# The order of one ScalarE copy and one exponential in a 16-head cross attention

### What does this kernel compute?

```python
q = (lat @ Wq).reshape(b, q_len, HEADS, DIM_HEAD).transpose(0, 2, 1, 3)   # lat: 4 x 256 x 128, 16 heads of 64
kv_input = jnp.concatenate([x, lat], axis=1)                              # 512 keys
k = (kv_input @ Wk)...; v = (kv_input @ Wv)...
sim = jnp.einsum('bhqd,bhfd->bhqf', q * SCALE, k)
sim = sim - jnp.max(sim, axis=-1, keepdims=True)
sim = jnp.where(kv_mask, sim, -jnp.inf)
out = jnp.einsum('bhqf,bhfd->bhqd', softmax(sim), v)
return out.transpose(0, 2, 1, 3).reshape(b, q_len, INNER) @ Wo
```

### What was edited?

The closure `high` that copies the queries' high half (and the other jobs of place "c") is no longer called after both exponentials of the first key tile, but between them: after `full`, before `hi`. Jobs "c" of the kinds "ao" and "lat" copy nothing on ScalarE in `high`, apart from the one "lat" job of step 3.

```diff
-            def exps(it, p, r):
+            def exps(it, p, r, between=None):
...
                 act.activation(full, src, ACT.Exp, scale=DH2 ** -0.5, bias=bias)
+                if between:
+                    between()
                 act.activation(hi, src, ACT.Exp, scale=DH2 ** -0.5, bias=bias).then_inc(s.c_exp_done, 1)
 
             def step(it, t):
                 jobs = c_jobs(t)
-                exps(it, t, 0)
-                if "c" in jobs:
-                    high(it, (t, "c"), jobs["c"])
+                exps(it, t, 0, (lambda: high(it, (t, "c"), jobs["c"])) if "c" in jobs else None)
                 exps(it, t, 1)
```

### What does the profiler show before the change?

The page is one execution under the profiler, slowest core; times in us unless marked ns, Lnnn a source line. Parts: engine busy times, 40 slices in busy tenths (PEclk is TensorE's granted clock), DMA queues, the critical chain, the costliest instruction groups (busy, mean ns, idle before and its releaser), DMA issues.

```text
span 763.7 us, 15577 instructions
## 1 busy us (share of the span) xinstructions
PE 594.1 (78%) x5721; PEld 392.3 (51%) x5721; DVE 573.0 (75%) x1043; ACT 326.3 (43%) x565; POOL 414.3 (54%) x349
## 2 busy tenths in 40 slices
PE   5399756798469558837137889999999997699997
PEld 5277522354244335425123456666676675467676
DVE  4837899659959987996967676676677666578885
ACT  2433200231132133114015478778868867356551
POOL 5424254417636653769574556656656657256561
PEclk9999977769769959967559899999999999989998
DMA  6311100000000000003210000000000000000000
GB/s 189 90 34 29 55 1 0 0 1 2 0 2 0 0 0 0 0 0 110 83 28 0 2 2 2 2 2 2 2 2 2 3 1 2 1 1 0 0 0 28
DMA packets 14163, 12.95 MB, mean 17 GB/s; under 512 B 3120, under 2 KB 11936, under 8 KB 14112
## 3 DMA queue, kind: packets, MB, share of 16 engines
q1 hardware_dynamic: 14112, 12.25, 5.7%
HBM read 11.72 MB, written 0.52 MB: 16 GB/s over the span
## 4 chain that ended last, share of the span: by engine, by line
PE 50%; DVE 30%; issue 8%; POOL 6%; ACT 5%; DMA 1%; DVEq 1%; POOLq 0%; SPq 0%; ACTq 0%; PEld 0%
DVE work L717 5%; PE banks L1034 4%; PE banks L1720 4%; DVE work L775 4%; PE banks L1045 3%; DVE nmax L1258 3%; PE banks L465 3%; PE banks L1063 2%; PE banks L1430 2%; PE banks L1431 2%; PE banks L1071 2%; PE banks L1432 2%; PE banks L467 2%; PE banks L1065 2%; PE banks L1064 2%
## 5 line engine op out<-in xcount | busy, mean ns | idle before, releaser
L1369 POOL TENSOR_TENSOR attn<-work,attn 128x512 f16<-128x512 f32 (+1 forms) x96 | 141.9, 1480 | 96.3 <-ACT attn L1166 96.2
L717 DVE TENSOR_TENSOR work<-banks,gatev 128x512 f32<-128x512 f32 x120 | 79.4, 684 | 16.9 <-PE banks L467 16.6
L1258 DVE TENSOR_REDUCE nmax<-banks 128x2 bf16<-128x1024 f32 x64 | 78.0, 1219 | 3.6 <-PE banks L1019 1.6
L1477 POOL TENSOR_SCALAR work<-work 128x512 f16<-128x512 f32 x64 | 53.0, 851 | 37.4 <-ACT work L1409 34.9
L465 PE MATMUL banks<-weights,xbTh 128*128 128x512 f16 x120 | 50.3, 419 | 28.5 <-DVE work L717 26.8
L1415 DVE TENSOR_TENSOR work<-work 128x512 f16<-128x512 f32 x64 | 57.1, 949 | 13.1 <-POOL work L1477 13.1
L845 POOL TENSOR_TENSOR work<-work 128x512 f32<-128x512 f32 x24 | 30.4, 1269 | 64.7 <-DVE work L717 62.6
L1165 ACT ACTIVATE work<-banks,maskbias 128x512 f32<-128x512 f32 x64 | 44.2, 691 | 46.9 <-PE banks L1045 46.9
L1720 PE MATMUL banks<-ident,work 128*128 128x128 f32 x276 | 51.6, 324 | 8.5 <-DVE work L1920 3.0
L490 PE MATMUL banks<-attn 64*128 64x256 f16 x64 | 20.5, 335 | 48.3 <-ACT work L631 39.2
L1063 PE MATMUL banks<-work,attn 128*128 128x65 f16 x512 | 49.9, 193 | 7.0 <-DVE nmax L1258 4.4
(11 more groups left out here) (275 smaller groups left out, 1882.6 us busy)
## 6 DMA issues: line engine op xcount, KB each, us to landing
stage<-in_L_ffn_w SPq DMA_DIRECT2D x8, 512.0 KB, 3.8
stage<-in_L_ffn_Wkv SPq DMA_DIRECT2D x4, 640.0 KB, 3.9
stage<-in_L_ffn_Wq SPq DMA_DIRECT2D x2, 640.0 KB, 4.5
xt<-in_x SPq DMA_DIRECT2D x1, 512.0 KB, 4.3
ct<-in_ctx SPq DMA_DIRECT2D x1, 512.0 KB, 5.9
wo<-in_L_xattn_Wo SPq DMA_DIRECT2D x1, 512.0 KB
stage<-in_L_xattn_Wv SPq DMA_DIRECT2D x1, 512.0 KB, 3.8
stage<-in_L_xattn_Wq SPq DMA_DIRECT2D x1, 512.0 KB, 3.6
```

Of the source, the lines that this page charges most:

```text
L717: dve.tensor_tensor(heads8(m.prod[:, k, e, :]), heads8(bank_pj[c % 2][:, :]), wide(g, DH1), ALU.mult).then_inc(s.prod_ready, 1)
L1258: dve.tensor_reduce(m.nmax[:, p % 2, i, :], banks[:, 6:8, :], AX.X, ALU.max, negate=True).then_inc(s.c_max_done, 1)
L1369: pool.tensor_tensor(m.Pl[:, p % 2, kts, :], m.Pf[:, kts, :], m.Ph[:, p % 2, kts, :], ALU.subtract).then_inc(s.c_P_lo, 1)
```

### How fast was the old version?

| what | value |
|---|---|
| median of 3 runs | 763.85 us (763.72 to 765.48) |
| the profiled execution: its own time | 765.38 us |
| the profiled execution: span | 763.7 us |
| PE busy | 594.1 us, 78% of the span |
| DVE busy | 573.0 us, 75% |
| POOL busy | 414.3 us, 54% |
| ACT busy | 326.3 us, 43% |
| chain that ended last | PE 50%, DVE 30%, issue 8%, POOL 6%, ACT 5% |

### What did the forecast say?

The prediction took a ScalarE and VectorE chain to delay TensorE's values in query steps: 13 x 0.38 = 4.9 us, about 5.2 us with a little more, from 763.8 us, giving 758.6 us, range 756.9 to 761.6 us.

### Faster or slower?

The kernel now needs 0.61% less time.

The changed kernel took 758.29 us (median of 14 runs) against 764.5 us for the kernel before (median of 14 runs, those of the front among them). These two medians are 6.2 us apart. The ratio on record is 0.9939, with a 95% interval of 0.9909 to 0.9968, which is 4.7 us of 764.5; it is taken over the fast runs, so that one slow run after, of 770.31 us, is not in it. The other runs after lie in three groups: eight between 756.89 and 758.83 us, two near 763 us and three near 766 us. The profiled execution, 766.21 us with a span of 764.5 us, is from the last group, so the two spans (763.7 before) can't be set against each other as wholes. The stages can.

The account below looks back on a forecast made before the run.

Parts of the forecast that it names:

- The copy was to start 0.5 us earlier: Queries' copy on ScalarE in a query step: without the second exponential ahead, it starts at about 520.02 instead of 520.53.
- TensorE was to take at most 0.48 us of it: End of a query step: TensorE's last value-projection matmul streams until about 522.65, the values begin at 523.13.
- 0.1 us a step was taken off: End of ScalarE's list: value copy and subtraction come forward little, next row maximum waits; 0.48 us becomes 0.38 us.
- 13 steps at 0.38 us: Values' wait for the row maximum, counted 13 times, once a query step: 4.9 us gained.
- little more: Gain from steps in which no wait of the values for the maximum is shown; raises 4.9 to about 5.2 us.
- no limit: GpSimd gets the first tile's operands some 0.6 us later, but was waiting before and after.
- The way to no gain: ScalarE's list, not TensorE, paces query steps: 763.8 us, or 765; chance within 0.3% 0.10, slower by over 0.3% 0.04.

### Why was the prediction right?

The main cause of the gain is that the queries' copy on ScalarE runs half a microsecond earlier, and TensorE's wait at the end of each query step (a step in which queries are projected, every second one) goes with it. In the kernel before, the values on TensorE waited for a line of work on two engines: exponential, exponential, copy on ScalarE, low half and row maximum on VectorE. With the second exponential out of that line, the copy starts 0.65 us behind the first exponential in place of 1.15, and a query step without an output projection lasts 6.68 in place of 7.16 us. Over steps 6 to 28, with 12 query steps, all at a full clock in both traces, this is 5.66 us (166.98 to 161.32). That the line bound, and no longer does, is shown by cutting VectorE's low half from 0.69 to 0.42 us: in the old order every one of these query steps fell by 0.27 us, in the new one by nothing. That it is the copy's place and not the exponential's is shown by delaying the float16 exponential alone: the steps stayed at 7.17 us and the kernel at 764.89 us.

The prediction was 758.6 us and the measured median 758.29 us. The mechanism held; that the two figures agree so closely is in part luck. The median lies at the upper edge of the lowest of three groups of runs, the two medians are 6.2 us apart and the ratio of the runs says 4.7 us, against a forecast of 5.2 us. Point by point:

- The copy was to start 0.5 us earlier, held by its bank and not by the exponential. It did, by 0.50 us: in the step read, the bank's last matmul ended 0.62 us behind the start of the first exponential, and the copy started at 0.65 us. The Trainium skill's page "ScalarE: Activation LUTs" says (section "What ACT_TABLE_LOAD costs") that back-to-back activations overlap by about 93 ns; the trace agrees, with 0.69 us exponentials that follow each other after 0.59 us in the old order.
- TensorE was to take at most 0.48 us of it, the gap between the end of its projection and the start of the values. That is what it took in steps 6 to 28: 7.16 to 6.68 us, and 8.79 to 8.31 us in the steps with an output projection. The values now start 0.22 us behind the matmul ahead of them, where they stood 0.70 us behind it.
- 0.1 us a step was taken off, since the value copy and its low half at the end of ScalarE's list would hold the next step's row maximum back. In steps 6 to 28 this term was mis-sized: the plain step (one without queries) behind a query step without an output projection (a short one) went from 6.47 to 6.49 us, a loss of 0.02 us. ScalarE's value copy started 5.14 us behind the first exponential against 5.12 before, not 0.1 us later. VectorE's subtraction of it came forward, from 5.96 to 5.82 us, since it had stood behind the division of the values, which now ran earlier. The mechanism is real and near: with the copy ahead of both exponentials, ScalarE runs later, and a short query step with its plain neighbour takes 13.84 us, more than the 13.63 us of the kernel before.
- 13 steps at 0.38 us, with a little for the rest, made 5.2 us. The count was wrong by one: 12 of the 13 waits of the values for the row maximum are in query steps, and the thirteenth, in step 3, has no queries and stayed. The 12 gave 5.66 us. The first three query steps gave nothing: step 0 took 5.60 and 5.62 us, step 2 took 9.30 us after, against 9.28 and 9.29 us in the two kernels with the copy in its old place that ran it at the same clock, and step 4 lost 0.57 us. So the "little more" did not come. With step 4 the changed steps give 5.1 us, close to the 5.2 us forecast. In the traced executions step 30 took 1.5 us back, at a lower granted clock; whether it does so in the quicker ones isn't known. What brings the quicker executions, near 757.5 us, further below 764.5 us than 5.1 us isn't shown either; stretches that the change doesn't touch vary by more than that.
- The loss in step 4 was not foreseen. The change also moves the one copy of step 3 that waits for VectorE ahead of a float16 exponential; ScalarE's list then ends later, and TensorE waits 1.30 in place of 0.72 us for the next row maximum. Step 4 took 8.16 or 8.17 us in the four traces with this order in step 3 and the copy not first, and 7.58 or 7.59 us in the three with the old one.
- GpSimd, whose first subtraction starts 0.56 us later (1.90 us behind the first exponential, 1.34 before), was to be no limit. In steps 6 to 28 it wasn't: the plain steps, whose values take these results, grew by 0.04 us at most, and the weight loads of the values waited for GpSimd at most 0.3 us a time.
- The way to no gain, that ScalarE's unbroken list sets the pace of the query step, didn't come about in steps 6 to 28, since the list hardly became longer. It is the next limit in the short query steps, and by way of step 3 it is what step 4 lost to.

### What carries over to other kernels?

When an engine runs a fixed list, look for the item that another engine waits for, and for the time at which its input was there: the gap between the two, here 0.54 us, is what a reordering can give, and the next engine's own stream caps it, here at 0.48 us. Move the item only as far as its input allows; one place further up and the whole list waits with it. Look at every item that the edit moves: here one copy of another kind, which waited for VectorE, came along and cost 0.57 us. Compare steps of equal work at equal clock and not whole times: here single executions of one kernel differ by more than the gain.

### What did the runs show of the hardware?

The stretches with unchanged instructions differ by more than the change is worth. The time to the first exponential of the attention was between 411.08 and 422.32 us in the eight traces, and the time from step 31 to the end between 117.28 and 123.10 us, with the granted clock between 0.50 and 1.00 in windows of the first (0.50, which is 1.2 GHz, from 375 to 400 us in all eight) and between 0.54 and 1.00 in windows of the second. The longest end, 123.07 to 123.10 us, came in three of the four traces whose step 30 was long, and 118.82 us in the fourth; the kernel before had 122.12 us with a short step 30. In the eight traces the clock of step 30 went with a half-microsecond rearrangement two steps ahead of it, at a cost of 1.5 us (1.3 us with the copy ahead of both exponentials), about three times that step's gain. This was not expected, one trace a kernel doesn't settle it, and its cause stays open.
